# Second cross attention with three key tiles to a step, nine buffers of exponentials, and keys, values and maxima in other places

### What is the reference?

```python
def _L1_xattn_ref(x, context, Wq, Wk, Wv, Wo, bo):
    B, N, D_MODEL, H, DH = (2, 256, 128, 16, 64)
    SCALE = DH ** (-0.5)
    b, n, _ = x.shape
    m = context.shape[1]
    q = (x @ Wq).reshape(b, n, H, DH)
    k = (context @ Wk * SCALE).reshape(b, m, H, DH)
    v = (context @ Wv).reshape(b, m, H, DH)
    scores = jnp.einsum('bihd,bjhd->bhij', q, k)
    attn = jax.nn.softmax(scores, axis=-1)
    out = jnp.einsum('bhij,bjhd->bihd', attn, v)
    out = out.reshape(b, n, H * DH)
    return out @ Wo + bo
```

### What does the change do?

A step takes three key tiles instead of two, so a head has 17 steps instead of 26. The ring of exponentials has nine buffers, numbered from each head's start. K items stand at fixed steps (0 to 5, 7 to 9, 11 to 13, 15); the four maxima of a chunk stand in the step after its keys, two in `mid` and two in `post` (the last chunk's: two in `post` of its own step, two in `mid` of the next). ScalarE takes its first three half-tiles ahead of the fills instead of the first two. The left-out part of the diff renames `pairs` to `triples` and takes the buffer from `at_.buffer(t)`.

```diff
@@ -892,14 +892,14 @@
         return lo if lo < OWN * BANK else lo + e * TAIL
 
     order = [*range(OWN, NCH), *range(OWN)]
-    pairs = [range(j, min(j + 2, NT)) for j in range(0, NT, 2)]
-    NJ = len(pairs)
+    triples = [range(j, min(j + 3, NT)) for j in range(0, NT, 3)]
+    NJ = len(triples)
     groups = [range(PER * c, PER * c + PER) for c in range(NT // PER)]
     groups += [range(PER * len(groups), NT - 1), range(NT - 1, NT)]
     NV, V_EARLY = len(groups), len(groups) - 3
 
     N_SUM = NT - 2
-    RING = 6
+    RING = 9
 
     class Part:
 
@@ -907,21 +907,19 @@
         def __init__(self, sums, fills, ends, values):
             steps = [[[], [], []] for _ in range(NJ if sums else NCH + 3)]
             pre, mid, post = range(3)
+            keys_at = dict(zip(order, (0, 1, 2, 3, 4, 5, 7, 8, 9, 11, 12, 13, 15)))
             if ends:
-                steps[4 if sums else 1][post] += [("U", 0, 0)]
+                steps[3 if sums else 1][post] += [("U", 0, 0)]
             if fills and sums:
                 steps[0][pre] += [("Q", 0, 0)]
-                for n, c in enumerate(order):
-                    steps[n if c >= OWN else 2 * c + 2][pre] += [("K", c, 0)]
-                maxima = [("M", c, m) for c in order for m in range(NTOK // 2)]
-                for j in range(1, NJ - 1):
-                    here = {4: 1, 6: 1}.get(j, 2) if j <= 6 else -(-len(maxima) // (NJ - 1 - j))
-                    for k in range(here):
-                        steps[j][mid if j == 4 or k >= 2 else post] += [maxima.pop(0)]
-                assert not maxima
+                for c, j in keys_at.items():
+                    steps[j][pre] += [("K", c, 0)]
+                    places = ((j, post), (j + 1, mid)) if c == order[-1] else ((j + 1, mid), (j + 1, post))
+                    for n, (at_step, k) in enumerate(places):
+                        steps[at_step][k] += [("M", c, 2 * n + m) for m in range(2)]
                 steps[NJ - 1][post] += [("T", 0, 0)]
             if ends:
-                steps[6 if sums else 4][post] += [("Y", 0, 0)]
+                steps[7 if sums else 4][post] += [("Y", 0, 0)]
             if fills and sums:
                 where = {item: (j, k) for j, step in enumerate(steps) for k, items in enumerate(step) for item in items}
                 for n, c in enumerate(order):
@@ -934,7 +932,10 @@
                     steps[n + 2][mid] += [("M", c, m) for m in range(NTOK // 2)]
                 steps[NCH + 2][mid] += [("T", 0, 0)]
             for v in values:
-                at_step = min(v + 3, NCH + 1) if not sums else 2 * v + 3 if v < V_EARLY else 2 * (v - V_EARLY) + 5
+                if not sums:
+                    at_step = min(v + 3, NCH + 1)
+                else:
+                    at_step = (PER * v + PER - 1) // 3 + 2 if v < V_EARLY else (6, 10, 11)[v - V_EARLY]
                 steps[at_step][pre] += [("V", v, 0)]
             self.sums, self.fills, self.ends, self.values = sums, fills, ends, values
             self.place, self.freed, self.copied = {}, [], []
@@ -1010,7 +1011,7 @@
 
             def buffer(self, t):
 
-                return (self.e * NT + t) % RING
+                return t % RING
 
             def shown(self, k):
 
@@ -1163,7 +1164,7 @@
                     pe.wait_ge(S["exp_done"], at_.heads(2 * NT, 2 * (before + t + 1)))
                     for h in range(2):
                         last = pe.matmul(acc[h * GROUP:(h + 1) * GROUP, :], v[0:size, t, e * GROUP:(e + 1) * GROUP],
-                                         p_full[0:size, (e * NT + t) % RING, cols(h)], start=(t == 0),
+                                         p_full[0:size, at_.buffer(t), cols(h)], start=(t == 0),
                                          stop=(t == NT - 1), skip_group_check=True)
                     last.then_inc(S["pv_done"], 1)
 
...
@@ -1253,36 +1254,42 @@
                                        slot[0:size, 0, 0:k * P].rearrange("p (t e) -> p t e", e=P), ACT.Copy)\
                            .then_inc(S["v_done"], 1)
 
-                def weights(t):
-
-                    size = tiles[t][1]
-                    if t >= RING or part is not head_0:
+                def buffer_free(t):
+
+                    if t >= RING:
                         act.wait_ge(S["pv_done"], at_.heads(NT, t - RING + 1))
-                        if t >= RING:
-                            act.wait_ge(S["sum_done"], at_.heads(N_SUM, max(1, t - RING)))
-                        elif t == RING - 1:
+                        act.wait_ge(S["sum_done"], at_.heads(N_SUM, max(1, t - RING)))
+                    elif part is not head_0:
+                        held = NT - 1 - (NT - 1 - t) % RING
+                        act.wait_ge(S["pv_done"], at_.heads(NT, held - NT + 1))
+                        if held == NT - 1:
                             act.wait_ge(S["fold_done"], at_.heads(1, 0))
                         else:
-                            act.wait_ge(S["sum_done"], at_.heads(N_SUM, t - RING + 2))
-                    for h in range(2):
-                        n = 2 * t + h
-                        act.wait_ge(S["s_ps"], at_.heads(2 * NT, n + 1))
-                        act.activation(p_full[0:size, at_.buffer(t), cols(h)], sc[0:size, n % 3, :], ACT.Exp,
-                                       scale=GROUP ** -0.5).then_inc(S["exp_done"], 1)
+                            act.wait_ge(S["sum_done"], at_.heads(N_SUM, held - N_SUM))
+
+                def weights(n):
+
+                    t, h = divmod(n, 2)
+                    size = tiles[t][1]
+                    if h == 0:
+                        buffer_free(t)
+                    act.wait_ge(S["s_ps"], at_.heads(2 * NT, n + 1))
+                    act.activation(p_full[0:size, at_.buffer(t), cols(h)], sc[0:size, n % 3, :], ACT.Exp,
+                                   scale=GROUP ** -0.5).then_inc(S["exp_done"], 1)
 
                 for j, (pre, _, _) in enumerate(part.steps):
                     copies = []
-                    if part.sums:
-                        for it in pre:
-                            if it[1] == "Q":
-                                fill(*it)
-                        weights(pairs[j][0])
+                    scores = [2 * t + h for t in triples[j] for h in range(2)] if part.sums else []
                     for it in pre:
-                        if it[1] != "Q" or not part.sums:
+                        if it[1] == "Q" and scores:
                             fill(*it)
-                    if part.sums:
-                        for t in pairs[j][1:]:
-                            weights(t)
+                    for n in scores[:3]:
+                        weights(n)
+                    for it in pre:
+                        if it[1] != "Q" or not scores:
+                            fill(*it)
+                    for n in scores[3:]:
+                        weights(n)
                     if part.ends and j == 0:
                         act.wait_ge(S["pv_done"], at_.heads(NT, 0))
                         act.wait_ge(S["o_done"], at_.heads(1, 0))
```

More of the change, by code:

```diff
@@ L1182, in body @@
                 for j, (pre, mid, post) in enumerate(part.steps):
-                    scores = [2 * t + h for t in pairs[j] for h in range(2)] if part.sums else []
+                    scores = [2 * t + h for t in triples[j] for h in range(2)] if part.sums else []
                     for it in pre:
@@ L1202, in body @@
                     if j == 0 and part.ends:
-                        for t in pairs[-1]:
+                        for t in triples[-1]:
                             weigh(t, prev, -NT)
@@ L1210, in body @@
                                        if part is not head_15 else (LOOPS + 1) * NV)
-                        if part is even and groups[V_EARLY][0] in pairs[j - 1]:
+                        if part is even and groups[V_EARLY][0] in triples[j - 1]:
                             pe.wait_ge(S["v_done"], at(at_.i, NV, 2 * NV))
-                        for t in pairs[j - 1]:
+                        for t in triples[j - 1]:
                             weigh(t, e, 0)
```

### What does the profiler show before the change?

The page is one execution under the profiler, slowest core; times in us unless marked ns, Lnnn a source line. Parts: engine busy times, 40 slices in busy tenths (PEclk is TensorE's granted clock), DMA queues, the critical chain, the costliest instruction groups (busy, mean ns, idle before and its releaser), DMA issues. The chain is left out here.

```text
span 4609.2 us, 69033 instructions
## 1 busy us (share of the span) xinstructions
PE 4179.2 (91%) x21854; PEld 2109.9 (46%) x21854; DVE 2837.9 (62%) x3507; ACT 2441.1 (53%) x4394; POOL 2822.2 (61%) x1598
## 2 busy tenths in 40 slices
PE   6999698989898997897899999999999999999973
PEld 2333354545455454333445454454544545445431
DVE  4888586867768685785555555555555555555406
ACT  1466475656656572464555555555555555555530
POOL 0000485756657581001688888888888888888870
PEclk8899899999999998798999999999999999999986
DMA  0000000000000000001000000000000000000000
GB/s 17 3 3 2 38 15 12 15 12 19 7 22 4 24 1 4 7 1 33 2 2 1 5 1 3 3 2 3 1 3 3 3 3 1 3 3 1 1 0 10
DMA packets 18231, 34.16 MB, mean 7 GB/s; under 512 B 3692, under 2 KB 12525, under 8 KB 17022
## 3 DMA queue, kind: packets, MB, share of 16 engines
q1 hardware_dynamic: 17918, 29.98, 2.0%
HBM read 29.44 MB, written 0.52 MB: 7 GB/s over the span
## 5 line engine op out<-in xcount | busy, mean ns | idle before, releaser
L1320 POOL TENSOR_TENSOR xat_p_sum<-xat_p_sum,xat_p_full 128x1024 f32<-128x1024 f32 x768 | 1834.0, 2388 | 229.7 <-ACT xat_p_full L1270 193.3
L1361 DVE TENSOR_REDUCE xat_part<-xat_ring 128x2 f32<-128x1024 f32 (+1 forms) x815 | 934.2, 1182 | 549.3 <-PE xat_ring L1139 546.6
L1270 ACT ACTIVATE xat_p_full<-xat_sc 128x512 f32<-128x512 f32 (+1 forms) x1632 | 870.0, 593 | 726.7 <-PE xat_sc L1179 690.6
L1165 PE MATMUL xat_acc<-xat_p_full,xat_v 128*64 128x512 f32 (+1 forms) x3264 | 792.0, 605 | 0.0
L1178 PE MATMUL xat_sc<-xat_q_hh,xat_k_hl 128*128 128x512 f32 (+1 forms) x1632 | 775.9, 475 | 15.1 <-ACT xat_p_full L1270 13.8
L1179 PE MATMUL xat_sc<-xat_q_lm,xat_k_h 128*128 128x512 f32 (+1 forms) x1632 | 645.1, 395 | 0.0
L1178 PEld LDWEIGHTS xat_sc<-xat_q_hh,xat_k_hl 128*128 128x128 f32 (+1 forms) x1632 | 302.9, 186 | 300.8 <-issue 155.1
L2012 POOL TENSOR_TENSOR loc_weights_n<-loc_probs,loc_rinv 128x512 f32<-128x512 f32 (+1 forms) x384 | 322.8, 862 | 168.0 <-DVE loc_rinv L2142 167.9
L1996 POOL TENSOR_TENSOR loc_sind<-loc_qk,loc_tab 128x512 f32<-128x512 f32 x192 | 239.8, 1271 | 229.7 <-DVE loc_squares L2065 168.5
L1165 PEld LDWEIGHTS xat_acc<-xat_p_full,xat_v 128*64 128x64 f32 (+1 forms) x3264 | 197.1, 136 | 368.6 <-issue 289.8
L1662 PE MATMUL loc_pr<-loc_w_qkv,loc_xs 128*128 128x512 f32 x576 | 295.6, 638 | 56.4 <-DVE loc_cosd L2059 42.8
(11 more groups left out here) (407 smaller groups left out, 6687.8 us busy)
## 6 DMA issues: line engine op xcount, KB each, us to landing
loc_w_qkv<-in_L_ffn_w SPq DMA_DIRECT2D x6, 1536.0 KB, 6.3
loc_w_o<-in_L_ffn_wo SPq DMA_DIRECT2D x6, 512.0 KB, 3.5
xat_ctxT<-in_ctxT SPq DMA_DIRECT2D x12, 256.0 KB, 2.7
xat_w_qk<-in_L_xattn_wqk SPq DMA_DIRECT2D x16, 128.0 KB, 2.0
loc_w<-in_L_ffn_w SPq DMA_DIRECT2D x6, 341.0 KB, 3.1
loc_w<-in_L_ffn_w SPq DMA_DIRECT2D x6, 192.0 KB, 2.3
L_xattn_keys<-in_ctxT SPq DMA_DIRECT2D x4, 256.0 KB
loc_rope<-in_rope SPq DMA_DIRECT2D x1, 1024.0 KB
```

The costliest lines, as they stand in the source:

```text
L1165: last = pe.matmul(acc[h * GROUP:(h + 1) * GROUP, :], v[0:size, t, e * GROUP:(e + 1) * GROUP], p_full[0:size, (e * NT + t) % RING, cols(h) ...
L1270: act.activation(p_full[0:size, at_.buffer(t), cols(h)], sc[0:size, n % 3, :], ACT.Exp, scale=GROUP ** -0.5).then_inc(S["exp_done"], 1)
L1320: pool.tensor_tensor(p_sum[:, e, :], first_in, p_full[:, at_.buffer(t), :], ALU.add)\
L1361: ins = dve.tensor_reduce(part[:, 2 * t:2 * t + 2, c], slot[:, :, 0:chunks[c][1]], AX.X, ALU.max)
```

### What were the times without the change?

| | |
|---|---|
| median of the runs | 4606.11 us |
| the profiled execution's own time | 4611.06 us |
| its span, mean granted TensorE clock | 4609.2 us, 0.952 |
| busy: PE / DVE / ACT / POOL | 4179.2 / 2837.9 / 2441.1 / 2822.2 us |
| GpSimd's additions of exponentials, L1320 | x768, 1834.0 us, 2388 ns each; the first at 2225.8 us |
| first addition of the last head | 4348.0 us |
| ScalarE's exponentials, L1270 | x1632, 870.0 us, 593 ns each |
| VectorE's maxima, L1361 | x815, 934.2 us, 1182 ns each |
| VectorE's key remainder, L1358 | x195, 131.5 us, 674 ns each |

### What was expected?

TensorE was taken to bound the changed stage, GpSimd only the last head. Fewer steps save 2.7 us a head, slot waits cost 1.6, leaving 1.1 us, times 15 about 17 us: 4589 us, between 4558 and 4625.

### Did it help?

The kernel now needs 0.7% more time.

The changed kernel takes 4644.66 us (median of four runs, 4642.59 to 4647.58) against 4607.52 us before (4601.73 to 4609.5). The ratio is 1.007, with a 95% interval of 1.0049 to 1.0091: slower by 0.7%, outside the predicted range of 4558 to 4625 us.

The account below looks back on a forecast made before the run.

Parts of the forecast that it names:

- TensorE bounds the heads, and GpSimd only the last one: In six heads TensorE's matmuls are busy 841.0 of 849.4 us; only the last head, 122 us, is paced by GpSimd.
- The stretch that was read as six heads: Profile stretch of the loop, 849.4 us, from which TensorE's busy time and the per-head cost of weighing were taken.
- The gain from fewer steps: In each head, 17 steps instead of 26 lose less TensorE time between kinds of work: up to 2.7 us a head.
- the slot wait of the keys: Second maximum in `mid` waits about 0.3 us for the keys' slot, nine steps of even heads, two of odd: 1.6 us average.
- nine buffers and ScalarE's order bring nothing: Neither costs nor brings time, since no exponential has waited long for a buffer.
- The 0.3 us per step: TensorE time lost at each of a head's 26 steps, from some 8 us of a head lost in all.
- the maxima cost 12 us of a head: Estimate for TensorE in each head: 50 pairs at the scores' 0.23 us, 12 us.
- the 8 us of a head: TensorE time lost at changes of work: 141.5 us of a head less about 132 to 134 us of summed work.
- The rival that the prediction gave for a slower kernel: Extra `mid` sections cancel the fewer steps' saving, leaving 1.6 us times 15: 4630 us; slower by over 0.2% had chance 0.22.

### Why was the prediction wrong?

The main cause of the slower time is one item in the wrong place. The change puts U, the matmul that sums the denominators, at the end of step 3 with two maxima behind it. Items share a ring of two PSUM slots, so the second maximum needs U's slot, which VectorE holds for a reciprocal of 3.36 us. TensorE, the engine that sets the time, stands still for 3.03 us in each of 14 heads (42.4 us), and in 13 of them its granted clock is half for 3.4 or 6.8 us around the end of the wait or right behind it (78.2 us with three more stretches at heads' ends, up to 39 us lost). With U moved to a step without maxima, and nothing else changed but the place of Y, the head's last product, the kernel takes 4568.6 us instead of 4644.7; the kernel before took 4607.5 us beside the changed kernel and 4611.3 beside this one. With U followed by two maxima in the kernel of two tiles per step, that one takes 4675.1 us. With half of the reciprocal left out the wait shrinks from 3.03 to 1.43 us, and the changed kernel takes 4611.6 us.

- That TensorE bounds the heads, and GpSimd only the last one, was right. The last head's additions took about the same time (114.6 us of GpSimd's time against 115.1). The stretch that was read as six heads lacks 4 of 853.6 us, which changes no term by 1%.
- The gain from fewer steps was put at 2.7 us of a head, from 0.3 us lost in each step. It was too small. With U out of the way the 15 heads are 35.7 us shorter than before, 2.4 us each, after paying 1.7 us of a head for the slot wait of the keys told below; together 4.1 us a head. The measured figure is that of the whole schedule without the fault. How it divides between fewer steps, nine buffers and ScalarE's order was not tried. The two traces say where it shows: of heads 2 to 13, counted from each matmul's start to the next one's, the scores take 58.4 us of a head before and 54.4 with U moved, weighing 47.6 and 46.4, keys and maxima together 24.9 and 27.4. Fourteen waits of TensorE for ScalarE, 3.1 us in all, are also gone. The prediction held that nine buffers and ScalarE's order bring nothing; no run shows this.
- The 0.3 us per step came from a sum in which the maxima cost 12 us of a head, 0.23 us each. There are 52 in a head, and in the trace of before two of them in a row start 0.34 us apart, with the next scores 0.32 us behind:

```profile
2682.61 0.50 PE L1137 MATMUL xat_ring<-xat_k_hl,xat_q_hh 64*128 64x512 f32 x1
...
2682.95 0.39 PE L1137 MATMUL xat_ring<-xat_k_hl,xat_q_hh 64*128 64x512 f32 x1
...
2683.27 0.50 PE L1178 MATMUL xat_sc<-xat_q_hh,xat_k_hl 128*128 128x512 f32 x1
```

  So they take about 17 us. Some 5 of the 8 us of a head that the prediction held to be lost at the steps were this. The sign of the gain came out right, but not from a sound sum.
- The slot wait of the keys, put at about 0.3 us in nine steps of an even head and two of an odd one, was right in mechanism and about right in size. In the changed kernel the second maximum in `mid` waits for VectorE to read the keys:

```profile
2531.28 0.50 PE L1140 MATMUL xat_ring<-xat_k_up,xat_q_hh 64*128 64x512 f32 x1
2531.97 0.49 PE L1138 MATMUL xat_ring<-xat_k_hl,xat_q_hh 64*128 64x512 f32 x1 [0.19 <-DVE xat_k_hl L1365]
```

  The starts are 0.69 us apart where two maxima otherwise start 0.34 apart; with U moved eight such waits show as idle time in an even head and two in an odd one, so up to 0.35 x 5 = 1.75 us per head, against 1.6 predicted.
- The step that failed is the account of what the new order costs. It looked for items that need a slot which is still being read, found the second maximum behind the keys (1.6 us of a head), and stopped there; a wait behind U was put at nothing. The same rule applied to U, which moved from the last place of its step to the place ahead of two maxima. Its reader takes longest among VectorE's on the ring: the reciprocal takes 3.36 us, where the maxima take 1.18 and the key remainder 0.67. The trace of before has it, from 2230 to 4300 us:

```profile
L1369 DVE RECIPROCAL xat_inv<-xat_ring 128x512 f32<-128x512 f32 x14 | 47.0, 3358 | 12.1 <-PE xat_ring L1150 12.1
```

  It would have priced the wait: 3.36 us less the 0.3 us of one maximum is the gap of 3 us, 42 us in 14 heads.
- The prediction took the clock for granted. The kernel before was at full clock in its heads, and no term allowed that a new wait on TensorE would cost twice: once as a wait, and once as slower matmuls behind it. That the clock's part is real is seen with U moved: TensorE's idle time in the heads fell by 41.5 us and its busy time, with the same matmuls, by 36.9. It is seen again where the two maxima were put ahead of U: the waits fell by only 10 us, but the heads by 42.6, with one stretch at half clock left. The Trainium skill, "TensorE: Matmul & The Clock Gate", section "Terms", takes the penalty as about the throttled time times the share of clock withheld; by that rule, an estimate, 78.2 us at half clock lose 39 us. The traces agree within 3 us: the busy time fell by 36.9 us, and the wait of 42.4 us and these 39.1 make 81.5, where 78.4 us came back with U moved.
- The rival that the prediction gave for a slower kernel, that the added `mid` sections cost as much as the fewer steps save (4630 us), did not happen, though 4630 us lies near the measured time: the schedule without the fault is 0.9% faster than before (ratio 0.9908, 0.9882 to 0.9933).

Together: from the first addition of the first head to that of the last, the rest of the schedule is worth -35.7 us, and U's place costs 78.4; the sum, +42.7 us, is the measured change of this stretch (2122.2 us before, 2164.9 after).

### What carries over to other kernels?

When items pass through a ring of n slots, moving one item changes which later item needs its slot; go through the new order and set the reader's duration of every item, the rare one too, against the work issued until the item n places on. Put the item with the slowest reader where enough work of the bounding engine follows before its slot is wanted again. A wait on TensorE that is new in a kernel at full clock should be priced above its own length, as the matmuls behind it may run at half clock; here that came to 36.9 us beside 41.5 us of waiting.

### What was not expected of the hardware?

- At a gap of 3.03 us the granted clock was half for 3.4 or 6.8 us, in 13 of 14 heads of the changed kernel; at a gap of 3.14 us in the two-tile kernel, in 11 of 14. Behind a gap of 1.43 us, with half of the reciprocal, it still fell in six of seven odd heads, but in none of the seven even ones; with two or three gaps of 1.0 to 1.9 us in a head, the maxima ahead of U, it fell once in 14 heads. Gaps of 1.6 to 2.2 us at the end of six even heads had no fall behind them in the kernel before and with U moved, but three in the changed kernel and five with half of the reciprocal. So the length of a gap alone did not tell whether the clock fell; what did is open. The counts are those of one profiled execution of each kernel.
- The reciprocal of 128x512 took VectorE 3.36 us, the product of the same size 0.69 us. The Trainium skill, "VectorE: DVE Perf Modes", section "First, the fixed hardware budget", says that the reciprocal runs as an iterative divide; that it costs 4.9 times the product here fits this, though no run tries the cause.
